# A transformer layer on eight cores: casts moved behind a store, reread tiles transposed later, and the last chunk's down projections split by tile

### What does this kernel compute?

```python
x = x + _layernorm(attn(_layernorm(x)))      # q, k, v, softmax, Wo; width 1024 inside
t = _layernorm(x)[:, perm].reshape(b * l, 16, 256)
t = jnp.einsum('bhd,hdm->bhm', t, up)        # up: 16 x 256 x 1024
t = jax.nn.gelu(t, approximate=False)
t = jnp.einsum('bhm,hmd->bhd', t, down)      # down: 16 x 1024 x 256
x = x + _layernorm(t.reshape(b * l, 4096)[:, unperm])
```

### Which lines change?

First, in the attention part GpSimd issues the two weight casts of a tile after that tile's x1 store instead of before it. Second, the transposes of reread tile 12 are placed later among the products of jobs 19 and 20; two of them now share product M5's gap with tile 13's. Third, in the last chunk each gelu writes over the head's up weights, which that group has used up. TensorE makes tile 14's down projections between the up projections, in pairs of heads, and tile 15's after all of them. Copies, statistics, normalisation, scaling and stores follow tile by tile. The previous chunk's last two scalings move from ScalarE to VectorE, and the last chunk's x1 pieces are loaded earlier, into other buffers.

```diff
@@ blocks_after @@
         if m <= M2:
             out += [(14 + m // 2, m % 2 * 2), (14 + m // 2, m % 2 * 2 + 1)]
-        else:
-            out.append((12, m - M3))
-    if j == 20 and m == M4:
-        out.append((12, 3))
-    elif j == 20 and m <= M3:
+        elif m >= M7:
+            out.append((12, m - M7))
+    if j == 20 and m <= M5:
+        out.append((12, 2 + m))
+    if j == 20 and M5 <= m <= M3:
         out.append((13, m - M5))
...
+def piece(cn, j):
+    if cn < 6:
+        return 2 * cn + j % 2, j // 2 * 1024
+    return 2 * cn + j // 4, j % 4 * 1024
...
@@ GpSimd, attention @@
+                    if t >= 1:
+                        pow_x(t - 1)
+                    store_x1(t)
                     for _i in range(2):
                         if t >= 2 and nud < 32:
                             cast_ud(nud)
                             nud += 1
-                    if t >= 1:
-                        pow_x(t - 1)
-                    store_x1(t)
...
@@ SyncE, last chunk @@
-                sy.wait_ge(s_dn.h, 112 + 8)
+                for b in range(4):
+                    sy.wait_ge(s_h2T[b].h, 32 * 8)
                 for j in range(8):
                     t, lo = piece(7, j)
                     sy.dma_start(out=xql[j][:], in_=x1_hh[t][:, lo:lo + 1024]
...
@@ TensorE, after the up projection of a group @@
+                        if gp >= 112:
+                            n = 112 + gi // 2
+                            if gi % 2 == 0:
+                                tn.wait_ge(s_fe.h, n - 3)
+                            for mt in range(8):
+                                i = tn.matmul(ps_f[n % 4][:, gi % 2, :], up_sb[gi][:, 0, mt, :],
+                                              dn_sb[gi][:, mt, :], start=(mt == 0), stop=(mt == 7))
+                            if gi % 2 == 1:
+                                i.then_inc(s_dn.h, 1)
+                            continue
...
+                for gi in range(16):
+                    n = 120 + gi // 2
+                    if gi % 2 == 0:
+                        tn.wait_ge(s_fe.h, n - 3)
+                    for mt in range(8):
+                        i = tn.matmul(ps_f[n % 4][:, gi % 2, :], up_sb[gi][:, 1, mt, :],
+                                      dn_sb[gi][:, mt, :], start=(mt == 0), stop=(mt == 7))
+                    if gi % 2 == 1:
                         i.then_inc(s_dn.h, 1)
...
@@ ScalarE @@
+                    if gg >= 112:
+                        s.activation(up_sb[gg - 112][:, :, 4 * h:4 * h + 4, :],
+                                     ps_m[h][:].rearrange("p m (k n) -> p k m n", k=2),
+                                     AF.Gelu).then_inc(s_gel.h, 1)
+                        return
...
-                    if cn >= 1 and gi in FIN_AT:
+                    if cn >= 1 and gi in FIN_AT and (cn < 7 or gi < 11):
                         fin(cn - 1, FIN_AT.index(gi))
...
@@ VectorE @@
+                for gi in range(16):
+                    if gi % 2 == 1:
+                        f_out_half(112 + gi // 2)
+                        f_stats_half(112 + gi // 2)
+                    if gi in FIN_AT:
+                        if gi >= 11:
+                            fin_6(FIN_AT.index(gi))
+                        add(6, FIN_AT.index(gi))
+                f_norm_half(0, False)
+                f_out_half(120)
+                f_norm_half(0, True)
+                f_stats_half(120)
+                f_out_half(121)
+                f_stats_half(121)
+                for j in range(4):
+                    add(7, j)
+                    f_out_half(122 + j)
+                    f_stats_half(122 + j)
+                for n in (126, 127):
+                    f_out_half(n)
+                    f_stats_half(n)
+                f_norm_half(1, False)
+                f_norm_half(1, True)
+                for j in range(4, 8):
                     add(7, j)
```

More of the change, by code:

```diff
@@ L211, in build_program @@
              (R + 24 * KB if i < 2 else slot(AT_AT + 1)) + 4 * (i % 2) * KB) for i in range(4)]
-    obl = [sb(f"obl{i}", [128, 1024], F32, (slot(V_AT) if i < 4 else XB) + i % 4 * 4 * KB)
-           for i in range(8)]
+    obl = [sb(f"obl{i}", [128, 1024], F32, slot(KT_AT[0]) + i * 4 * KB) for i in range(4)] + ob
     xq = [sb(f"xq{i}", [128, 1024], BF16, M + 256 + i * 2 * KB) for i in range(2)]
-    xql = [sb(f"xql{i}", [128, 1024], BF16, slot(WO_AT[i // 4]) + i % 4 * 2 * KB) for i in range(8)]
+    xql = [sb(f"xql{i}", [128, 1024], BF16, (B if i < 4 else slot(AT_AT)) + i % 4 * 2 * KB) for i in range(8)]
     at = [M + 6400]
@@ L532, in _ @@
                             nud += 1
-                    if t >= 1:
-                        pow_x(t - 1)
-                    store_x1(t)
                 assert nud == 32
                 pow_x(T - 1)
-                def piece(cn, j):
-                    t = 2 * cn + j % 2
-                    return t, (j // 2) * 1024
                 def load_xq(cn, j):
@@ L549, in load_xq @@
                                 ).then_inc(s_xq[n % 2].h, 16)
-                for cn in range(8):
+                for cn in range(7):
                     g.wait_ge(s_mv4.h, cn + 1)
@@ L554, in _ @@
                                     in1=cst[:, 2:4], op=ALU.pow).then_inc(s_r4.h, 1)
[L555 to L565, removed]
+                    load_xq(cn, 0)
+                    load_xq(cn, 1)
+                    for j in range(8):
+                        t, lo = piece(cn, j)
+                        n = 8 * cn + j
+                        g.wait_ge(s_add.h, n + 1)
+                        g.dma_start(out=out_h[t * 128:(t + 1) * 128, lo:lo + 1024],
+                                    in_=ob[n % 4][:]).then_inc(s_os[n % 4].h, 16)
+                        if j + 2 < 8:
+                            load_xq(cn, j + 2)
+                for k in range(2):
+                    g.wait_ge(s_mv4.h, 8 + k)
+                    g.tensor_tensor(out=rstd4[:, 14 + k:15 + k], in0=ve4[:, k:k + 1],
+                                    in1=cst[:, 2:3], op=ALU.pow).then_inc(s_r4.h, 1)
             @blk.sync
@@ L1158, in fin @@
                 def fin(cn, j):
-                    t = 2 * cn + j % 2
-                    lo = (j // 2) * 1024
+                    t, lo = piece(cn, j)
                     n = 8 * cn + j
-                    if j == 0:
+                    if cn < 7 and j == 0:
                         s.wait_ge(s_cc.h, cn + 1)
                     if cn == 7:
+                        if j % 4 == 0:
+                            s.wait_ge(s_cc.h, 8 + j // 4)
                         if j == 0:
-                            s.wait_ge(s_dn.h, 112 + 6)
+                            s.wait_ge(s_up.h, 256)
+                        if j >= 4:
+                            s.wait_ge(s_os[j - 4].h, 16 * 14)
                         dst = obl[j]
@@ L1175, in fin @@
                         dst = ob[n % 4]
-                    s.activation(dst[:], f_raw[:, j % 2, lo:lo + 1024], AF.Identity,
+                    s.activation(dst[:], f_raw[:, t % 2, lo:lo + 1024], AF.Identity,
                                  bias=cc4[:, t:t + 1], scale=rstd4[:, t:t + 1]).then_inc(s_fin.h, 1)
@@ L1562, in f_out, with f_out_half, f_stats_half, f_norm_half @@
                                   ps_f[gg % 4][:]).then_inc(s_fe.h, 1)
+                def f_out_half(n):
+                    k, p = divmod(n - 112, 8)
+                    v.wait_ge(s_dn.h, n + 1)
+                    if p % 2 == 0:
+                        v.wait_ge(s_fin.h, 48 + 4 * k + p // 2 + 1)
+                    v.tensor_copy(f_raw[:, k, p * 512:(p + 1) * 512],
+                                  ps_f[n % 4][:].rearrange("p a m -> p (a m)")).then_inc(s_fe.h, 1)
+                def f_stats_half(n):
+                    k, p = divmod(n - 112, 8)
+                    v.wait_ge(s_fe.h, n + 1)
+                    v.bn_stats(bnst[:, k, p, :], f_raw[:, k, p * 512:(p + 1) * 512]
+                               ).then_inc(s_bn4.h, 1)
+                def f_norm_half(k, end):
+                    if not end:
+                        v.wait_ge(s_bn4.h, 56 + 8 * k + 8)
+                        v.bn_aggr(mv4[:, k, :], bnst[:, k, :, :]).then_inc(s_ag4.h, 1)
+                        v.wait_ge(s_ag4.h, 8 + k)
+                        v.tensor_scalar(out=ve4[:, k:k + 1], in0=mv4[:, k, 1:2], scalar1=EPS,
+                                        scalar2=None, op0=ALU.add).then_inc(s_mv4.h, 1)
+                        return
+                    v.wait_ge(s_r4.h, 8 + k)
+                    v.scalar_tensor_tensor(out=cc4[:, 14 + k:15 + k], in0=mv4[:, k, 0:1],
+                                           scalar=-1.0, in1=rstd4[:, 14 + k:15 + k],
+                                           op0=ALU.mult, op1=ALU.mult).then_inc(s_cc.h, 1)
+                def fin_6(j):
+                    t, lo = piece(6, j)
+                    n = 48 + j
+                    v.wait_ge(s_cc.h, 7)
```

(10 more changed lines are left out.)

### Where does the old version spend its time?

The page is one execution under the profiler, slowest core; times in us unless marked ns, Lnnn a source line. Parts: engine busy times, 40 slices in busy tenths (PEclk is TensorE's granted clock), DMA queues, the critical chain, the costliest instruction groups (busy, mean ns, idle before and its releaser), DMA issues.

```text
span 1611.7 us, 32287 instructions; the slowest of 8 cores (1599.3 to 1611.7 us)
## 1 busy us (share of the span) xinstructions
PE 1536.9 (95%) x12246; PEld 1182.6 (73%) x12288; DVE 857.0 (53%) x1424; ACT 653.1 (41%) x820; POOL 205.6 (13%) x371
## 2 busy tenths in 40 slices
PE   2889999998999999999999999989999999999995
PEld 2778999887888888854444444434688888888884
DVE  6575666674634434331562633727546656655655
ACT  3331322114010111121452443524767777776775
POOL 4100101010101111010010111101001111211110
PEclk8989999999999999999999999999999999999997
DMA  9995798988698885699376994988976668767755
GB/s 140 165 166 88 122 147 156 174 142 147 116 161 117 132 131 92 124 190 171 79 130 114 182 159 82 199 181 253 308 246 173 185 190 173 211 188 197 182 128 212
DMA packets 156070, 260.10 MB, mean 161 GB/s; under 512 B 99760, under 2 KB 107952, under 8 KB 144304
## 3 DMA queue, kind: packets, MB, share of 16 engines
q0 software_dynamic: 42640, 175.13, 58.2%
q1 hardware_dynamic: 113280, 82.90, 20.9%
HBM read 284.21 MB, written 80.74 MB: 226 GB/s over the span
## 4 chain that ended last, share of the span: by engine, by line
PE 84%; DMA 9%; DVE 3%; issue 2%; ACT 1%; POOL 0%; DVEq 0%; POOLq 0%; ACTq 0%; SPq 0%
PE bank L813 31%; PE ps_f L974 14%; PE ps_m L960 14%; PE ps_p L906 9%; PE ps_p L891 7%; PE ps_s L861 6%; DMA xb<-x 4%; DMA x_scr<-u 2%; DMA u<-x 2%; PE ps_g L771 2%; PE ps_t L745 1%; DMA xh<-h_scr 1%; DMA fb<-wk 1%; DVE pb L1434 1%; DVE obl L1588 1%
## 5 line engine op out<-in xcount | busy, mean ns | idle before, releaser
L813 PE MATMUL bank<-A,fb 128*128 128x256 bf16 x2816 | 317.9, 273 | 1.5 <-DVE A L1238 1.5
L813 PEld LDWEIGHTS bank<-A,fb 128*128 128x128 bf16 x2816 | 275.7, 98 | 34.0 <-issue 1.7
L1155 ACT ACTIVATE midT<-ps_m 128x1024 bf16<-128x1024 f32 x256 | 248.0, 1020 | 117.0 <-PE ps_m L960 116.7
L960 PE MATMUL ps_m<-h2T,ud_sb 128*128 128x256 bf16 x2048 | 244.5, 273 | 0.5 <-ACT midT L1155 0.5
L974 PE MATMUL ps_f<-ud_sb,midT 128*128 128x256 bf16 x2048 | 244.3, 273 | 0.0
L813 PE MATMUL bank<-S,fb 128*128 128x256 bf16 x2112 | 242.3, 273 | 1.1 <-ACT sd L1031 1.1
L906 PE MATMUL ps_p<-wo_sb,oT 128*128 128x512 bf16 x1004 | 222.9, 380 | 6.7 <-DVE pb L1434 5.7
L813 PEld LDWEIGHTS bank<-S,fb 128*128 128x128 bf16 x2112 | 205.3, 98 | 24.6 <-issue 1.4
L960 PEld LDWEIGHTS ps_m<-h2T,ud_sb 128*128 128x128 bf16 x2048 | 200.1, 98 | 24.4 <-issue 0.8
L974 PEld LDWEIGHTS ps_f<-ud_sb,midT 128*128 128x128 bf16 x2048 | 200.3, 98 | 23.2
L906 PEld LDWEIGHTS ps_p<-wo_sb,oT 128*128 128x128 bf16 x1024 | 100.2, 98 | 127.4 <-issue 7.3
(11 more groups left out here) (108 smaller groups left out, 1420.2 us busy)
## 6 DMA issues: line engine op xcount, KB each, us to landing
out<-ob POOLq DMA_DIRECT2D x56, 512.0 KB, 4.3
fb<-wk POOLq DMA_DIRECT2D x32, 512.0 KB, 10.7
fb<-wv POOLq DMA_DIRECT2D x32, 512.0 KB, 9.0
x_scr<-u POOLq DMA_DIRECT2D x16, 1024.0 KB, 16.5
xf<-x_scr SPq DMA_DIRECT2D x16, 1024.0 KB, 6.8
ud_sb<-ud_scr SPq DMA_DIRECT2D x16, 1024.0 KB, 20.1
xq<-x_scr POOLq DMA_DIRECT2D x56, 256.0 KB, 5.7
u<-x POOLq DMA_DIRECT2D x13, 1024.0 KB, 13.8
```

Of the source, the lines that this page charges most:

```text
L813: i = tn.matmul(to, b_form(s, m)[:, ct, :], a_form(un, m)[:, ct, :], start=(fresh and ct == 0), stop=(ct == 15), skip_group_check=not fresh)
L960: i = tn.matmul(ps_m[h][:, mi, :], up_sb[gi][:, kt, mt, :], h2T[:, 2 * gi + kt, :], start=(kt == 0), stop=(kt == 1))
L1155: s.activation(midT[gg % 2][:, 4 * h:4 * h + 4, :], ps_m[h][:], AF.Gelu).then_inc(s_gel.h, 1)
```

### How fast was the old version?

| what | value |
|---|---|
| median of 3 runs | 1617.41 us (1613.0 to 1617.67) |
| the profiled execution | 1613.26 us, span 1611.7 us (core 4) |
| TensorE busy | 1536.9 us (95%) |
| VectorE, ScalarE, GpSimd busy | 857.0, 653.1, 205.6 us |
| granted TensorE clock, core 4 | 0.982 |
| last matmul ends, on the chain | 1592.39 us |
| last addition of x1, on the chain | starts 1606.19 us, 1.22 us |
| copy of a down projection, 128x512 (L1561) | 0.69 us |
| final scaling in a chunk, 128x1024 (L1176) | 1.24 us |
| DMA share of 16 engines, 1010 to 1115 us | 0.90 |

### What did the forecast say?

With TensorE busy for 95% of the span, only its waits and the end after its last matmul could give time back. Gains of 1.8 + 2 + 1.8, some 5.5 us off 1617.4, gave 1611.8 us, range 1605.5 to 1617.5.

### What happened to the run time?

Run time went up by 4.3%.

The changed kernel took 1688.6 us (median of 6 runs, 1670.61 to 1797.4) beside 1616.2 us for the kernel before in the same series (6 runs). The ratio is 1.0427, with a 95% interval of 1.0378 to 1.0475: 4.3% slower.

A forecast was written before the change was run, and what follows sets the result against it.

The forecast's parts named there:

- the one on GpSimd's queue: Attention part: casts move behind the x1 store, same bytes before the next load ends; only an idle gap, about 2 us, won.
- The strongest way to the other side: Next residual load behind two casts lands 6 us later, gelu holds TensorE 3 us more in last chunk: 1623 us.
- Reread tiles: TensorE's 4.5 us wait for stored tile 12: its first transpose one 1.75 us product later, so about 1.8 us goes.
- Last chunk: Kernel's end: tile 14's finishing work goes under tile 15's down projections; net gain about 1.5 to 2 us.
- VectorE's backlog: From tile 14's last product on, VectorE has some 18.5 us of work against TensorE's 14; about 3 us comes back.
- The term that was mis-sized: Last chunk: ScalarE's 1.94 us gelu per group, another 1.24 in six groups, against TensorE's 2.62; costs 0.5 to 1 us.

### Why was the prediction wrong?

The prediction was 1611.8 us, 0.3% faster; the measured time is 1688.6 us, 4.3% slower and far outside its range of 1605.5 to 1617.5 us.

**The main cause is the new place of the casts behind the store of x1.** With the casts alone moved, the kernel before took 1688.57 us beside 1612.25; with everything changed except the casts, it took 1611.79 us. Before, the casts stood ahead of the store, the store landed late, and the load of the next residual had to wait for it. That late landing kept the load away from the DMA transpose of the probabilities, which runs on SyncE's queue and the same 16 DMA engines: the load went out 5.2 us after a transpose that landed after 7.1 us. With the casts behind the store, the store can land early, and the load goes out at once, behind casts that still move and beside a transpose that has just begun (0.9 us after it in the step that was read). Then a transpose took up to 60.9 us, where none on any core had taken more than 11.4 from 860 to 1210 us, and the load, the store and a cast beside it took 50 to 55 us each. On the slowest core TensorE waited 50.8 us for tiles without their residual, against 5.7 before, and 30.4 us for probabilities that were not transposed: 75.5 of the 80.0 us by which the longest span grew.

**In these runs it took the two together.** With the load held back until the transpose had landed, casts still behind the store, no transpose in that stretch took more than 15.2 us on any core and the kernel took 1627.82 us. With the casts left out and the load free, none took more than 8.8 us and the kernel took 1604.56 us. That it must be casts is not shown: with plain stores of 1 MB in their place, two cores that are not among those compared had transposes of 38.7 and 40.0 us.

**The step that failed** is the one on GpSimd's queue: that it carries the same bytes before the next load ends, so that only an idle gap of some 2 us could be won. It counted the bytes of one queue in sequence. It left out what the old wait did for the other queue, and it took for granted that the engines keep their rate however the two queues mix. Instead of 2 us won, moving the casts alone cost 4.0%. The strongest way to the other side was also looked for in this queue alone (a load 6 us late), at 1623 us. The store did land sooner, 12.9 us after its issue against 17.3 in one step, and with the casts alone moved a core that met no slow transpose had no wait for a residual. It spanned 1597.7 us, which is within the 1595.6 to 1613.2 us of the cores of the kernel before on that chip, so a gain in time is not shown. All eight cores must be spared for it to count, and in none of the measured executions were they.

**Reread tiles: the direction is right, the size is not sure.** Transposing tile 12 one product later was to win 1.8 us. On the slowest cores the wait for that tile fell from 4.5 us (core 4) to 1.7 us (core 7); the mean of all eight cores fell from 3.0 to 1.6 us, and two cores waited 2.0 and 2.7 us for ScalarE in its place. On average attention began at 686.3 us instead of 688.2, 1.9 us earlier, but two executions whose kernels are alike up to there differ by 1.6 us. One effect was not in the sum: on core 4 before, the granted clock was 0.50 (1.2 GHz) in the product behind the wait of 4.5 us (16 matmuls in 3.41 us), and on core 7 after, it stayed at 1.00 behind the wait of 1.7 us (1.75 us).

**Last chunk: right behind the last matmul, wrong ahead of it.** Behind the last matmul 5.2 us were to go and 3 to come back as VectorE's backlog. The tail fell from 19.3 to 16.7 us, by 2.6; the copy of the last result ended 3.4 us after the matmuls. The term that was mis-sized is ScalarE's: 0.5 to 1 us of delay for TensorE was forecast and 3.0 us came (60.68 against 57.65 us from the chunk's first matmul to its last). The largest single wait was 1.5 us, where a scaling of the chunk before (1.24 us) ran ahead of the gelu of a group that now takes TensorE 2.62 us instead of 3.5. The forecast's own figures allowed for that: in each of six groups ScalarE has 1.94 + 1.24 us of work against 2.62, 0.56 us too much, or 3.4 us if the groups between make nothing good. The last chunk as a whole gave nothing: 77.4 against 77.0 us.

With the casts put back, tile 12's gain and the last chunk together measured 1.0004 (0.9988 to 1.002). That leaves room for a gain of at most 1.9 us, so the 2.4 us that the waits and the chunk of the two traces add up to did not show in the time.

The page "DMA: Bandwidth & Descriptors" of the Trainium skill says under "Queues, rings and completion order" that each DMA engine goes round between the queues that have work, a packet at a time. The traces do not show the turns. They show that the transposing queue's packets became slow (on average 0.31 us instead of 0.03) and that the other queue's transfers slowed with them, and the total rate fell from 196 to 71 GB/s between 900 and 930 us.

### What carries over to other kernels?

A late landing can be doing a job: before moving a transfer out of the way of another, ask what the wait for it has been keeping apart, on the other queues too. Look at every transfer in flight when a DMA transpose starts, above all where loads and casts are queued without a gap. With eight cores the slowest decides, so an overlap that spoils some of them, now one and now another, costs the kernel its worst core every time.

### What did the runs show of the hardware that was not expected?

Where a DMA transpose met casts and a load here, the rate of all the core's DMA traffic fell, not its own alone. From 900 to 930 us, before:

```profile
GB/s 243 380 428 372 353 280 91 201 290 42 120 109 175 164 120 44 142 76 131 164 153 115 197 197 109 98 104 191 224 257 399 437 361 217 98 268 248 14 59 172
DMA packets 5944, 5.88 MB, mean 196 GB/s; under 512 B 4272, under 2 KB 5278, under 8 KB 5558
q1 hardware_dynamic: 5182, 1.56, 29.5%
```

and after:

```profile
GB/s 113 170 99 44 23 12 12 12 12 12 12 25 33 60 71 81 117 72 102 157 129 122 130 90 89 64 79 86 63 50 47 40 79 39 48 70 47 98 98 115
DMA packets 1664, 2.12 MB, mean 71 GB/s; under 512 B 1258, under 2 KB 1395, under 8 KB 1511
q1 hardware_dynamic: 1355, 0.38, 88.3%
q0 software_dynamic: 308, 1.72, 49.5%
```

The first GB/s row swings between 14 and 437; the second stands at 12 for six slices of 0.75 us. The packets of the queue that transposes (q1) take 88.3% of sixteen engines' time to move 0.38 MB, where they took 29.5% to move 1.56 MB; worked out from these rows, a packet of it took 0.31 us on average instead of 0.03 (before with one plain load among them). From 895 to 930 us each of the eight cores moved 186 to 196 GB/s before and 66 to 137 after. The runs show when this happens; why the engines lose their rate, whether it is the casts' kind or only their length, and whether the traffic of the other cores has a part in it, they do not settle.
